# Node-attention opening: u turned in f32 and split after the turn, with the exponentials' f16 cast and subtraction made per tile of 512 columns

## What was changed

The high and low f16 parts of u are made after the transpose rather than before it: TensorE turns u in f32 (four transposes for each quarter in place of eight in f16), ScalarE copies the result out of PSUM as the high part (512 columns), and VectorE subtracts that from PSUM for the low part. The high part of h goes from VectorE to GpSimd. The low part of u on GpSimd and the casts of h and u on VectorE are gone. In the attention, GpSimd's cast and VectorE's subtraction work on one tile of 512 columns at a time, and TensorE waits for each tile. The hand-written orders of all engines for the first nine pairs are new. Four of the places in W_AFTER and T_AFTER move by one.

```diff
@@ -80,8 +80,8 @@
 
 W_0 = [15, 22, 29, 36, 43, 50, 57, 64]
 W_1 = [15, 21, 27, 33, 40, 48, 56, 64]
-W_AFTER = (W_0, W_1, [15, 20, 29, 35, 46, 51, 61, 67], [24, 26, 33, 35, 41, 49, 57, 64])
-T_AFTER = ((), (), [20, 25, 36, 41, 52, 57, 68, 73], ())
+W_AFTER = (W_0, W_1, [15, 20, 29, 35, 46, 51, 61, 67], [24, 26, 33, 35, 42, 49, 57, 64])
+T_AFTER = ((), (), [20, 25, 37, 41, 53, 57, 69, 73], ())
 V_AFTER = tuple([t + 1 for t in ts] for ts in T_AFTER)
...
-        u0p = adj_t[:, :, 6 * CW:7 * CW].bitcast(F16).rearrange("p c (t r f) -> p c t r f", r=2,
-                                                                t=2)
...
-        ps_t16 = ps_t[:, :, :].bitcast(F16)
...
-            def quarter(buf, q):
-
-                return buf[:, 2 * q:2 * q + 2]
-
-            def low_u(q):
-                pool.wait_ge(u_hi_ok, q + 1)
-                g.tensor_tensor(quarter(u0p, q)[:, :, :, LO, :], quarter(u0f, q),
-                                quarter(u0p, q)[:, :, :, HI, :], ALU.subtract).then_inc(u_ok, 1)
+            def high_h(q):
+                pool.wait_ge(relu_ok, q + 1)
+                dst = h_a[:, BC * q:BC * (q + 1), :, 0:D].rearrange(
+                    "p (c t) r f -> p c t r f", t=2)
+                g.tensor_copy(dst[:, :, :, HI, :], h0f[:, 2 * q:2 * q + 2]).then_inc(hi_ok, 1)
 
             def low_h(q):
                 pool.wait_ge(hi_ok, q + 1)
                 dst = h_a[:, BC * q:BC * (q + 1), :, 0:D].rearrange(
                     "p (c t) r f -> p c t r f", t=2)
-                g.tensor_tensor(dst[:, :, :, LO, :], quarter(h0f, q), dst[:, :, :, HI, :],
+                g.tensor_tensor(dst[:, :, :, LO, :], h0f[:, 2 * q:2 * q + 2], dst[:, :, :, HI, :],
                                 ALU.subtract).then_inc(split0_ok, 1)
 
 
@@ -336,9 +330,8 @@
                 pool.wait_ge(exp_done, p + 1)
                 if p >= 2:
                     pool.wait_ge(e_used, 2 * p - 2)
-                at = 2 * p % RING
-                g.tensor_copy(e_parts[:, HI, at:at + 2, :], ez[:, at:at + 2, :]
-                              ).then_inc(ehi_done, 1)
+                for at in (2 * p % RING, 2 * p % RING + 1):
+                    g.tensor_copy(e_parts[:, HI, at, :], ez[:, at, :]).then_inc(ehi_done, 1)
 
             def root_degree(c):
 
@@ -347,37 +340,32 @@
 
             rstd0(0)
             rstd0(1)
+            high_h(0)
+            low_h(0)
+            high_h(1)
             rstd0(2)
-            low_h(0)
+            norm_u(0)
             low_h(1)
-            norm_u(0)
+            high_h(2)
             rstd0(3)
-            low_u(0)
+            high_h(3)
+            low_h(2)
             norm_u(1)
-            low_u(1)
-            low_u(2)
-            low_u(3)
+            low_h(3)
+            high_h(4)
+            low_h(4)
+            high_h(5)
+            low_h(5)
             norm_u(2)
+            high_h(6)
+            low_h(6)
             high_pair(0)
-            low_u(4)
+            high_h(7)
+            low_h(7)
             high_pair(1)
             norm_u(3)
-            low_h(2)
-            high_pair(2)
-            low_u(5)
-            high_pair(3)
-            high_pair(4)
-            low_u(6)
-            low_h(3)
-            high_pair(5)
-            low_h(4)
-            high_pair(6)
-            low_u(7)
-            high_pair(7)
-            low_h(5)
-            high_pair(8)
-            low_h(6)
-            low_h(7)
+            for p in range(2, 9):
+                high_pair(p)
             for c in range(NCH):
                 for k in range(9 if c == 0 else 0, NP):
                     high_pair(NP * c + k)
@@ -482,16 +470,15 @@
 
             def put_ut(q):
                 act.wait_ge(ut_ps, q + 1)
-                a.activation(u_t[:, :, CW * q:CW * (q + 1)],
-                             ps_t16[:, q % 2, :].rearrange("p (r i) -> p r i", r=2), ACT.Copy
-                             ).then_inc(ut_ok, 1)
+                a.activation(u_t[:, HI, CW * q:CW * (q + 1)], ps_t[:, q % 2, :], ACT.Copy
+                             ).then_inc(ut_hi_ok, 1)
 
             def exp_pair(p):
 
 
                 act.wait_ge(z_done, p + 1)
                 if p >= 2:
-                    act.wait_ge(elo_done, p - 1)
+                    act.wait_ge(elo_done, 2 * (p - 1))
                 at = 2 * p % RING
                 a.activation(ez[:, at:at + 2, :], score_banks[bank_of(p)], ACT.Exp, scale=beta_s,
                              bias=shift_c).then_inc(exp_done, 1)
@@ -512,48 +499,48 @@
             relu_quarter(1)
             cast_unit(0)
             cast_unit(1)
+            relu_quarter(2)
+            cast_unit(2)
+            relu_quarter(3)
+            cast_unit(3)
+            relu_quarter(4)
+            put_ut(0)
+            put_ut(1)
+            cast_unit(4)
+            relu_quarter(5)
             act.wait_ge(params_in, 16 * N_PARAMS)
             a.activation(e_alpha, alpha_c, ACT.Exp, scale=-1.0).then_inc(sig_e, 1)
-            relu_quarter(2)
-            cast_unit(2)
-            cast_unit(3)
-            relu_quarter(3)
-            relu_quarter(4)
-            relu_quarter(5)
-            cast_unit(4)
+            cast_unit(5)
+            put_ut(2)
             relu_quarter(6)
-            cast_unit(5)
-            put_ut(0)
+            put_ut(3)
             cast_unit(6)
-            relu_quarter(7)
             cast_unit(7)
-            put_ut(1)
-            cast_unit(8)
             act.wait_ge(col_ok, 2)
             exp_pair(0)
+            relu_quarter(7)
+            cast_unit(8)
             exp_pair(1)
             cast_unit(9)
-            put_ut(2)
+            exp_pair(2)
             cast_unit(10)
-            exp_pair(2)
+            put_ut(4)
+            exp_pair(3)
             cast_unit(11)
-            exp_pair(3)
-            put_ut(3)
+            put_ut(5)
+            exp_pair(4)
             cast_unit(12)
-            exp_pair(4)
+            exp_pair(5)
             cast_unit(13)
-            put_ut(4)
-            exp_pair(5)
+            put_ut(6)
+            exp_pair(6)
             cast_unit(14)
-            exp_pair(6)
+            exp_pair(7)
             cast_unit(15)
-            exp_pair(7)
+            exp_pair(8)
             cast_unit(16)
-            put_ut(5)
-            exp_pair(8)
+            put_ut(7)
             cast_unit(17)
-            put_ut(6)
-            put_ut(7)
             cast_unit(18)
             unit = 19
             for p in range(9, PAIRS):
...
@@ -739,12 +726,9 @@
                 v.tensor_scalar(rs0[:, g], rs0[:, g], H_SCALE, None, ALU.mult
                                 ).then_inc(scale_ok, 1)
 
-            def high_h(q):
+            def square_h(q):
 
                 dve.wait_ge(relu_ok, q + 1)
-                dst = h_a[:, BC * q:BC * (q + 1), :, 0:D].rearrange(
-                    "p (c t) r f -> p c t r f", t=2)
-                v.tensor_copy(dst[:, :, :, HI, :], h0f[:, 2 * q:2 * q + 2]).then_inc(hi_ok, 1)
                 for b in range(BC):
                     k = BC * q + b
                     h = h0f[:, k // 2, k % 2, :]
@@ -761,14 +745,19 @@
 
             norm_pairs = norm0.rearrange("p (c t) -> p c t", t=2)
 
-            def high_u(q):
+            def scale_u(q):
 
                 dve.wait_ge(norm_ok, q // 2 + 1)
                 cs = slice(2 * q, 2 * q + 2)
                 v.tensor_tensor(u0f[:, cs], h0f[:, cs], norm_pairs[:, cs, :].unsqueeze(3)
-                                .broadcast_to([P, 2, 2, D]), ALU.mult)
-                dve.drain()
-                v.tensor_copy(u0p[:, cs, :, HI, :], u0f[:, cs]).then_inc(u_hi_ok, 1)
+                                .broadcast_to([P, 2, 2, D]), ALU.mult).then_inc(u_ok, 1)
+
+            def low_ut(q):
+
+                dve.wait_ge(ut_hi_ok, q + 1)
+                cols_q = slice(CW * q, CW * (q + 1))
+                v.tensor_tensor(u_t[:, LO, cols_q], ps_t[:, q % 2, :], u_t[:, HI, cols_q],
+                                ALU.subtract).then_inc(ut_ok, 1)
 
             def x_minus_h(c, blocks):
 
@@ -809,10 +798,11 @@
 
             def low_pair(p):
 
-                dve.wait_ge(ehi_done, p + 1)
-                at = 2 * p % RING
-                v.tensor_tensor(e_parts[:, LO, at:at + 2, :], ez[:, at:at + 2, :],
-                                e_parts[:, HI, at:at + 2, :], ALU.subtract).then_inc(elo_done, 1)
+                for g_s in (2 * p, 2 * p + 1):
+                    dve.wait_ge(ehi_done, g_s + 1)
+                    v.tensor_tensor(e_parts[:, LO, g_s % RING, :], ez[:, g_s % RING, :],
+                                    e_parts[:, HI, g_s % RING, :], ALU.subtract
+                                    ).then_inc(elo_done, 1)
 
             def att_evac(c):
 
@@ -865,48 +855,56 @@
             stats0(1)
             scale0(0)
             stats0(2)
-            high_h(0)
-            high_h(1)
+            scale0(1)
+            square_h(0)
+            square_h(1)
             norm0_in(0)
```

(80 more changed lines are left out.)

## The computation

```python
h = jnp.maximum(_layernorm(x, axis=-1), 0.0)
# layer 0
deg = jnp.clip(adj.sum(axis=1), 1.0)
dis = deg ** (-0.5)
diffusion = (dis[:, None] * adj * dis[None, :]) @ h - h
norms = jnp.maximum(jnp.linalg.norm(h, axis=-1), COS_EPS)
sim = h @ h.T / (norms[:, None] * norms[None, :])
attn = softmax(beta * sim * adj, axis=1)
x = x + diffusion + sigmoid(alpha) * (attn @ h - h)
# layers 1 to 3 each aggregate adj @ relu(layernorm(x)) again, with a weight product and,
# in layer 3, tanh and arctanh maps of row norms
```

## Where the time went without the edit

| | before |
|---|---|
| profiled execution, us | 914.35 |
| its span, us | 912.6 |
| TensorE busy, share | 851.5 us, 93% |
| VectorE busy | 617.4 us, 68% |
| ScalarE busy | 490.7 us, 54% |
| GpSimd busy | 276.2 us, 30% |
| mean granted TensorE clock | 0.991 of full speed |
| GpSimd cast of a pair, 128 x 1024 (L340), mean in 200 to 212 us | 1.04 us |
| VectorE subtraction of a pair, 128 x 1024 (L814), mean of all | 1.234 us |
| VectorE scaling of a quarter, 128 x 512 (L768), as at 24.64 us in the timeline | 0.68 us |

### Profiler output for the unedited kernel

How to read it: one execution, slowest core, us unless ns; L and a number is a source line. 1 busy time by engine, 2 the same in 40 slices (tenths; PEclk the granted TensorE clock), 3 DMA queues, 4 the chain that set the end, 5 groups by cost and what they waited for, 6 DMA issues and landing times.

```text
span 912.6 us, 18173 instructions
## 1 busy us (share of the span) xinstructions
PE 851.5 (93%) x6496; PEld 510.1 (56%) x6496; DVE 617.4 (68%) x1655; ACT 490.7 (54%) x1027; POOL 276.2 (30%) x253
## 2 busy tenths in 40 slices
PE   0489999999999999999999999999999999999992
PEld 0256777777777777654444455555455555555451
DVE  6999989898999999962445413323046676637776
ACT  3869888888988887641222211111055556434543
POOL 4585434343444354422212100000022231213221
PEclk9999999999999999999999999999999999999997
DMA  8899999999999996000000000000000000000000
GB/s 263 208 202 223 240 259 234 289 231 262 254 262 258 237 257 141 2 1 1 1 1 1 0 1 1 1 1 1 1 1 1 1 1 1 1 1 24 24 24 24
DMA packets 96079, 89.77 MB, mean 98 GB/s; under 512 B 74369, under 2 KB 79617, under 8 KB 96001
## 3 DMA queue, kind: packets, MB, share of 16 engines
q1 hardware_dynamic: 92352, 88.11, 41.3%
q10 hardware_dynamic: 3648, 0.61, 0.4%
HBM read 69.81 MB, written 2.10 MB: 79 GB/s over the span
## 4 chain that ended last, share of the span: by engine, by line
PE 73%; DVE 11%; issue 6%; ACT 4%; POOL 2%; DVEq 2%; DMA 1%; ACTq 1%; POOLq 0%
PE ps_acc L1358 29%; PE ps_acc L1269 16%; PE ps_s L1251 11%; PE ps_t L1358 7%; PE ps_t L1251 5%; DVE e_parts L814 2%; POOL att_sb L397 2%; PE ps_s L1420 2%; DVE ps_s L807 1%; DMA cols<-in_L_gnn_beta 1%; PE ps_s L1388 1%; ACT e_parts L625 1%; ACT adj_t L479 1%; ACTq L461 1%; DVE ez L1124 1%
## 5 line engine op out<-in xcount | busy, mean ns | idle before, releaser
L1269 PEld LDWEIGHTS ps_acc<-h_a,e_parts 128*128 128x128 f16 x3072 | 185.7, 97 | 37.7 <-DVE e_parts L814 7.7
L1269 PE MATMUL ps_acc<-h_a,e_parts 128*128 128x129 f16 x3072 | 197.4, 219 | 5.3 <-DVE e_parts L814 5.1
L1358 PE MATMUL ps_acc<-adj_t,stage 128*128 128x512 fp8e4 x896 | 198.9, 379 | 0.0
L340 POOL CAST e_parts<-ez 128x1024 f16<-128x1024 f32 x128 | 139.1, 1086 | 189.9 <-PE ps_acc L1269 96.5
L1358 PE MATMUL ps_acc<-adj_t,h_a 128*128 128x512 fp8e4 x768 | 170.3, 379 | 0.0
L814 DVE TENSOR_TENSOR e_parts<-ez,e_parts 128x1024 f16<-128x1024 f32 x128 | 157.8, 1234 | 17.8 <-POOL e_parts L340 15.9
L1358 PEld LDWEIGHTS ps_acc<-adj_t,stage 128*128 128x128 f16 x896 | 87.1, 98 | 98.9
L1251 PE MATMUL ps_s<-u_t 128*128 128x512 f16 x534 | 133.3, 388 | 7.5 <-ACT u_t L485 5.0
L470 ACT ACTIVATE bytes<-stage 128x1024 uint8<-128x1024 f32 x128 | 133.9, 1046 | 0.9 <-DVE x L775 0.6
L496 ACT ACTIVATE ez<-ps_s,scal 128x1024 f32<-128x1024 f32 x89 | 107.1, 1204 | 45.8 <-DVE ps_s L807 44.4
L584 ACT ACTIVATE ez<-x,small 128x128 f32 (+1 forms) x96 | 39.6, 482 | 159.7 <-DVE small L982 159.7
(11 more groups left out here) (158 smaller groups left out, 829.8 us busy)
## 6 DMA issues: line engine op xcount, KB each, us to landing
stage<-in_adj SPq DMA_DIRECT2D x128, 512.0 KB, 5.0
x<-in_x SPq DMA_DIRECT2D x4, 512.0 KB, 8.2
adj_t<-bytes SPq DMA_TRANSPOSE x128, 5.1
out<-x SPq DMA_DIRECT2D x8, 256.0 KB, 2.2
kernel_sb<-in_L_gnn_kernel ACTq DMA_DIRECT2D x1, 64.0 KB, 7.0
w_sb<-in_L_gnn_W ACTq DMA_DIRECT2D x1, 64.0 KB, 8.2
embed_top<-in_L_gnn_embed ACTq DMA_DIRECT2D x1, 64.0 KB, 8.3
embed_top<-in_L_gnn_layer ACTq DMA_DIRECT2D x1, 64.0 KB, 7.5
```

The costliest lines, as they stand in the source:

```text
L340: g.tensor_copy(e_parts[:, HI, at:at + 2, :], ez[:, at:at + 2, :]).then_inc(ehi_done, 1)
L1269: last = t.matmul(att_acc[:, b, 0:D + 1], e_parts[:, re, g_s % RING, P * b:P * (b + 1)], h_a[:, s, rh, 0:D + 1], start=(s == 0 and n == 0 ...
L1358: last = t.matmul(acc, h[:, k, r, :], adj_f8[:, k // 2, CW * c:CW * (c + 1), k % 2], start=(k == 0 and r == LO), stop=(k == NB - 1 and r = ...
```

## Measured

The edit saved 1.1% of the run time.

The new kernel takes 905.17 us (median of 4 runs, 904.78 to 905.76) beside 914.15 us for the kernel before on the same chip; the ratio is 0.9894, 95% interval 0.9875 to 0.9914. The profiled execution's span went from 912.6 to 903.2 us, so 9.4 us are to be found in the two traces. Products are numbered by pair from 0, so pair 9 is the tenth.

A forecast was written before the change was run, and what follows sets the result against it. TensorE was taken to bound the steady attention, VectorE and ScalarE's queue order the opening. Only the opening's gain counted, 6.5 us inherited by the end, with steady attention and later layers at zero: 908.2 us, range 902.5 to 914.

The forecast's parts named there:

- The steady attention is bound by TensorE and the cut into tiles costs nothing there.: About 85 to 385 us: TensorE binds; VectorE's extra 0.06 us a pair fits in its 5.2 us to spare.
- The first tile is also handed on sooner, so I count zero.: Steady attention: handing over tile by tile passes the first tile on earlier; counted as zero.
- VectorE gains 2 to 4 us, plus 1.8 us of parameter wait.: Opening: casts leaving VectorE outweigh the subtractions it gets by 2 to 4 us, plus 1.8 us less waiting for parameters.
- The late copy holds up the first scores, and with the new order they and the exponentials start 6 or 7 us sooner.: Opening: ScalarE's copy moves from 32.37 to 25 us, scores from 33.4 to near 27, exponentials 6 or 7 us sooner.
- Order and lighter work add up.: Opening: VectorE's relief and the earlier scores and exponentials were taken together, for 6.5 us that the end inherits.
- f32 transposes cost TensorE 2 us more.: Turning u in f32 was charged to TensorE at perhaps 2 us more in all.
- The moved entries of the later layers are zero.: Layers behind the attention: the moved steps were counted as zero.
- The way to the other side, handover blocking of 0.1 us a pair.: VectorE's subtraction and GpSimd's second cast block each other in 128 pairs, f32 transposes eat the gain: about 920 us; slower 0.10.

## Looking back

### Why the prediction was right, and which of its steps were not

The forecast was 908.2 us, faster, with a range of 902.5 to 914; measured were 905.17 us against 914.15. The direction and the place, the first 80 us, were right.

The main cause is that two queues that bound the opening one after the other were both shortened. Before, the chain of work ran through ScalarE's queue until the first exponential at 41.49 us: a wait of 3.1 us for the parameters, then a copy of u that ScalarE came to only at 32.37 us, then the first scores at 33.44 us. The new order takes that away, and the first exponential starts at 35.88 us. Behind it VectorE's queue binds, and it has less to do: up to the product of pair 9 it was busy for 69.0 us before and for 61.8 us now, 7.2 us less beside a lead of 7.7 us. Of that, 4.2 us are 16 casts (9.7 us) exchanged for eight subtractions (5.5 us), and about 3.1 us are instructions that stay and stretch less beside GpSimd's.

Runs show that VectorE's queue is what binds the new kernel. With the eight casts of h put back on VectorE it took 908.02 us, 2.9 more, although GpSimd had less to do. With eight subtractions added in GpSimd's idle time it took 908.30 us, and VectorE's tile subtractions went from 724 to 898 ns. With the first scores 4.2 us later, behind two further turns, it took 904.59 us, no more. That both shortenings are needed is shown by the halves: the new order with the old operations took 923.08 us, the new operations in the old order 915.69 us, beside 913.84 us before.

- **The steady attention is bound by TensorE and the cut into tiles costs nothing there.** Right: the pitch is 2.67 us in both. VectorE was put at 0.06 us more a pair. Two tile subtractions undisturbed take 1.28 us against 1.23 us for a pair, as forecast, but its busy time rose by 0.15 us a pair, to 79.41 of 80 us, since the wait for GpSimd moved into the instruction.
- **"The first tile is also handed on sooner, so I count zero."** Mis-sized. With pairs put back the new kernel took 906.40 us and the product of pair 9 came 1.1 us later; the tiles are worth about 1.2 us, nearly all in the opening, where TensorE waits for single subtractions.
- **VectorE gains 2 to 4 us, plus 1.8 us of parameter wait.** Right as a mechanism, too small: VectorE is busy for 7.2 us less up to pair 9. I priced the casts that leave and the subtractions that come (4.2 us), but took GpSimd's 12.6 us for u only as a stage between scaling and transpose. It also held up VectorE's neighbouring instructions: 12.8 us of stretching before and 6.8 after. The mean of 981 ns for a scaling that takes 680 ns undisturbed had it in view. The parameter wait on the chain was ScalarE's 3.1 us and not VectorE's 1.8.
- **The late copy holds up the first scores, and with the new order they and the exponentials start 6 or 7 us sooner.** Right for the kernel before, where that copy is on the chain. The copy came at 24.20 us (25 forecast), the scores at 26.28 us (27 forecast) and the exponentials 5.6 us sooner. But the start did not have to be that early: VectorE takes the scores up only at 34.55 us, and a start at 30.50 us cost nothing. How much a start at 33.44 us, as before, would cost the new kernel was not measured.
- **Order and lighter work add up.** The sum treated them so, and they don't. With the order alone, turns of u waited 13.2 us for GpSimd's low part. With the operations alone, VectorE idled 6.7 us between 20 and 40 us, waiting for the parameters and for ScalarE's copy. How far these losses depend on where the operations that one order lacks were queued stays open.
- **f32 transposes cost TensorE 2 us more.** Wrong, and no row stood behind it: they took 5.6 us up to 85 us against 5.5 us for the f16 ones, and at full pace 0.60 us for four against 0.61 us for the eight that they replace.
- **The moved entries of the later layers are zero.** Mis-sized. They stand where TensorE waited 0.3 to 1.4 us for a result. With the old entries the new kernel took 906.38 us; by the trace about 0.7 us of the difference is theirs, a size that the spread of the traces leaves uncertain.
- **The way to the other side, handover blocking of 0.1 us a pair.** The blocking is there, 0.33 us a pair (1.61 against 1.28 us), but the subtraction before had waited 0.3 us for the same cast, so nothing reached TensorE.

The gain came out at 9.0 us where 6.5 were forecast: the tiles gave 1.2 us and the lists about 0.7 us that stood as zero. The rest, some 7 us, is near the 6.5 forecast, but that is in part luck: VectorE's relief was put too low, and f32 transposes were charged 2 us that they did not cost.

### What to carry to other kernels

When one engine's queue sets a stage, ask of each instruction moved there or away not only its own time but what it does to that engine's instructions that run beside it; a mean that lies well above the shortest duration of the same form is the row to look for. An early start of a stage is worth nothing beyond the moment at which the engine that consumes it gets to it: look when the consumer takes the result up, not when it is complete. Ask also which queue binds next once the first is shortened. And a new queue order and the operations that it is made for should be judged together, since each half alone can lose: here the order alone cost 9.2 us and the operations alone gained nothing.

### What the runs showed of the hardware

- A subtraction on VectorE with both inputs in SBUF and a GpSimd cast or subtraction in SBUF hold each other up: the tile subtraction's mean went from 724 to 898 ns with eight GpSimd subtractions of 1.14 us added, and GpSimd's pair of tile casts took 1.17 us in the steady attention and 1.52 us at 50.45 us of the new kernel, beside VectorE's subtractions. The products with the adjacency, which take one input from PSUM and one from SBUF, did not stretch: 1.22 us in every trace, with the GpSimd work added too.
- VectorE instructions with one input in SBUF are hit as well: a cast of 128 x 512 to f16 (L771 of before) took 0.43 us undisturbed and 1.22 us at 34.65 us, and a step over 8 columns (L759 of before) 0.17 us undisturbed and 1.17 us at 35.97 us. GpSimd ran a subtraction at both times.
- An f32 transpose of 128 x 128 takes about twice as long as an f16 one (0.60 us for four, 0.61 us for eight), so here turning an f32 tile once and splitting it afterwards costs TensorE nothing more than turning two f16 halves.
- TensorE can run at half pace where the granted clock reads full. Before, the third pair of scores at 42.74 us took 2.75 us for six matmuls at a granted clock of 0.50 of full speed, the level of 1.2 GHz, behind 1.44 us of idle time. The first scores, at 33.44 us, ran at that same pace, with weights loaded every 0.43 us from 33.84 us on, yet the profile gives 1.00 for 33.44 to 38.50 us. TensorE had been idle for 5.03 us ahead of them and had done eight transposes before that. In the steady attention six such matmuls are issued in 1.3 us, 0.22 us each, the level of 2.4 GHz.
